# Chunk 0's convolution on VectorE and as diagonals on TensorE, eps on GpSimd, and new orders of the instruction streams

## The chip, the cores and the metric

The kernel runs on the eight cores of one Trainium2 chip. Every core works on two of the sixteen sequences (two "chunks"), with nothing exchanged between cores. The time is the device time in microseconds (us) of the slowest core. TensorE is called PE in the profile, VectorE DVE, ScalarE ACT, GpSimd POOL, and SP is the engine whose queue issues most DMAs.

## What is computed

A sequence is 256 positions by 128 channels. It goes through one Mamba layer, a small feed-forward network, and a sum over eight gated experts:

```python
x = x + mamba(layernorm(x, g1, b1))                  # attention part
#   xi, z = split(xn @ in_proj.T)                    256 + 256 channels
#   xc = silu(conv4(xi) + conv_b)                    causal, 4 taps, each channel alone
#   dt, B, C = split(xc @ x_proj.T); dt = softplus(dt @ dt_proj.T + b)
#   h_t = exp(dt*A)*h_{t-1} + dt*B*xc ; y_t = <h_t, C_t>     16 states, scan over 256 positions
#   y = (y + D*xc) * silu(z) ; return y @ out_proj.T
x = x + ffn(layernorm(x, g2, b2))                    # relu, 512 hidden
x = layernorm(x_in + x)
for e in range(8):  acc += (silu(x @ Wg[e]) * (x @ Wu[e])) @ Wd[e]
return layernorm(x + acc)
```

## The kernel before

**Layout.** Inside the Mamba part channels lie on the 128 partitions; the 256 channels are two tiles of 128, and both tiles lie side by side in a `128x512` operand. The 16 states of a chunk are 16 steps `g` (16 to 31 for chunk 1). For each step ACT computes the decay (`exps`, L660) into a bank of PSUM, POOL computes `dbx(g)` (L1074, called "w" in the tables) into one of eight slots, DVE runs `scan(g)` (L895) and then `read(g)` (L904, times C), and PE adds the slot into `ps_y` (`sum_y`, L425). For chunk 1 the first twelve reads are added by POOL into `chain` (`add`, L1083), then PE adds the chain and the last four (`sum_chain`, L434, `sum_last`, L438).

**Stages.** The prologue (layernorm, in_proj with the convolution, x_proj, dt_proj) of chunk 0 comes first and stands alone. The scans of chunk 0 follow, with chunk 1's convolution, projections and part of its decays (`aside`, kept in SBUF and brought back by `bring`, L679) beside them. Then come chunk 0's out_proj, second layernorm, feed-forward net and third layernorm (`norm2`, `ffn1`, `ffn2`, `norm3`, `turn23`, `split_x`). Then 32 steps of half an expert each: g 0 to 15 for chunk 0, beside which chunk 1's scans and feed-forward net run, and g 16 to 31 for chunk 1. Each step has `gates(g)` and `ups(g)` (six matmuls each, the weights split into a high and a low part), `silu` on ACT, `times` on DVE (L955) and `down` on PE. Weights are split by ACT (`split_hi`, L702) and POOL (`split_lo`, L1099). `x_lo` (L945, inside `split_x`) is written at the very start of each chunk's expert steps, so its two start times mark them.

**The convolution before.** The four taps are folded into in_proj's weights: `conv_row` is loaded, PE spreads it over the partitions (`spread_rows`, L349, one row of weights times ones), DVE multiplies it into four weight matrices (`scale_taps`, L854), and `conv(c, t)` (L367) runs four matmuls for each tile on shifted views of `xnT`. A float32 matmul is two passes in the profile, so it shows as two instructions.

**What sets the order.** Each engine executes its instructions strictly in the order written. The fixed parts are written out; the movable ones come from the tables `PE_AT`, `DVE_AT`, `ACT_AT`, `POOL_AT` and `SP_AT`, which give a name a place: `beside(a, b)` issues what lies in that range, so that `"add 11": 6.4` is a position, not a time. `wake(n)` (L343) issues n filler matmuls that keep PE active.

**Layernorm.** `ln_stats` has DVE take statistics (L822, L826) and add eps (L829); POOL raises to the power -0.5 (`rsqrt`, L1058); DVE normalises (L834).

## Time and profile before

| | |
|---|---|
| median of three runs | 165.05 us (164.8 to 166.18) |
| the profiled execution | 166.81 us, its longest span 165.0 us (core 5) |
| spans of the other cores | 161.8 to 163.3 us |
| busy, core 5 | PE 141.1, DVE 111.9, ACT 96.7, POOL 92.1 us |
| mean granted clock of TensorE, core 5 | 0.975 |

The profiled execution's own time is its span and 1.8 us around it, and it lies 1.76 us above the median of the three runs. The share of busy time is a mean over stages: it is high for PE because the last forty microseconds are nearly all matmuls, while other engines are full in the middle. The granted clock is in shares of 2.4 GHz: 1.00 is that level, 0.50 is 1.2 GHz. In the first microseconds the profile writes a granted clock of 1.00 although the matmuls there take the time that they take at half clock; there the duration of a row tells the level.

### The profile page before, as it was taken

The numbers are of one execution on the slowest core, as the hardware profiler recorded it, in microseconds if no ns is written. First come the engines' busy times: TensorE is split into PE (matmuls) and PEld (weight loads), VectorE is DVE, ScalarE is ACT, GpSimd is POOL, SyncE is SP. The second block draws the span as 40 slices with busy tenths as digits, with TensorE's granted clock in tenths as the row PEclk, the third lists the DMA queues.
The fourth block names the chain that finished last, engine by engine and source line by source line (L and its number), as shares of the span: only waits on it lengthen the run. The fifth ranks groups of instructions, "written<-read, shape, count | busy, mean of one in ns | idle before, by whom it ended". The sixth has DMA issues, their size and how long they took to land.

```text
span 165.0 us, 2605 instructions; the slowest of 8 cores (161.8 to 165.0 us)
## 1 busy us (share of the span) xinstructions
PE 141.1 (85%) x851; PEld 114.6 (69%) x851; DVE 111.9 (68%) x203; ACT 96.7 (59%) x183; POOL 92.1 (56%) x82
## 2 busy tenths in 40 slices
PE   5999669886666959899997989999969999999980
PEld 3378465433323849698895976787849999999970
DVE  2452489999897980889999854281365568776632
ACT  4222799999999945676546750214345745555510
POOL 3110059999968987789999999860043601000001
PEclk9999999999999996999999999999987999999998
DMA  5870069902798068517000000000000000010001
GB/s 130 200 250 2 8 61 258 279 14 66 146 303 258 0 136 245 131 64 233 21 6 0 0 0 0 6 0 0 0 0 0 4 0 0 4 32 0 2 0 36
DMA packets 11508, 11.94 MB, mean 72 GB/s; under 512 B 1214, under 2 KB 7398, under 8 KB 11495
## 3 DMA queue, kind: packets, MB, share of 16 engines
q1 hardware_dynamic: 11205, 11.68, 26.8%
q8 instruction: 7, 0.11, 0.3%
q10 hardware_dynamic: 290, 0.09, 0.2%
q14 instruction: 6, 0.05, 0.1%
HBM read 11.45 MB, written 0.33 MB: 71 GB/s over the span
## 4 chain that ended last, share of the span: by engine, by line
issue 33%; PE 26%; POOL 18%; DVE 12%; ACT 7%; DMA 2%; POOLq 1%; DVEq 0%; ACTq 0%
POOL slots L1074 8%; POOL chain L1083 6%; DVE slots L895 5%; POOL w_lo L1099 3%; ACT ps_d L660 3%; DVE slots L904 3%; PE ps_d L349 2%; PE ps_d L367 2%; PE ps_d L475 2%; PE ps_d L479 2%; DMA sg<-conv_row 2%; PE ps_d L476 1%; PE ps_d L465 1%; PE ps_y L343 1%; POOL rstd L1058 1%
## 5 line engine op out<-in xcount | busy, mean ns | idle before, releaser
L1074 POOL TENSOR_TENSOR slots<-u,b_rep 128x512 f32<-128x512 f32 x31 | 38.9, 1276 | 12.5 <-DVE b_rep L888 11.9
L895 DVE TENSOR_TENSOR_SCAN slots<-ps_d,slots 128x512 f32<-128x512 f32 (+1 forms) x33 | 38.2, 1179 | 1.5 <-ACT ps_d L660 1.0
L1058 POOL TENSOR_TENSOR rstd<-ve,minus_half 128x2 f32<-128x2 f32 x8 | 5.6, 698 | 46.1 <-DVE ve L829 46.0
L475 PE MATMUL ps_d<-x_hi,w_lo 128*128 128x256 f32 x84 | 25.7, 306 | 1.5 <-ACT x_hi L698 0.7
L714 ACT ACTIVATE sg<-ps_d 128x512 f32<-128x512 f32 x21 | 12.5, 593 | 19.4 <-PE ps_d L479 19.4
L479 PE MATMUL ps_d<-x_lo,w_hi 128*128 128x256 f32 x84 | 23.6, 281 | 0.0
L476 PE MATMUL ps_d<-x_hi,w_hi 128*128 128x256 f32 x84 | 23.5, 279 | 0.0
L955 DVE TENSOR_TENSOR hm<-sg,ps_d 128x512 f32<-128x512 f32 x21 | 14.3, 681 | 8.8 <-PE ps_d L479 7.9
L1099 POOL TENSOR_TENSOR w_lo<-w_stage,w_hi 128x1024 fp32r<-128x1024 f32 x8 | 19.0, 2372 | 2.3 <-ACT w_hi L702 2.3
L425 PE MATMUL ps_y<-slots,ident 128*128 128x512 f32 x30 | 15.3, 607 | 5.7 <-DVE slots L904 5.7
L475 PEld LDWEIGHTS ps_d<-x_hi,w_lo 128*128 128x128 f32 x84 | 16.0, 190 | 3.5 <-issue 2.1
L904 DVE TENSOR_TENSOR slots<-slots,ps_c 128x512 f32<-128x512 f32 x25 | 16.2, 673 | 3.1 <-PE ps_c L399 3.1
L476 PEld LDWEIGHTS ps_d<-x_hi,w_hi 128*128 128x128 f32 x84 | 16.0, 191 | 0.6 <-issue 0.5
L479 PEld LDWEIGHTS ps_d<-x_lo,w_hi 128*128 128x128 f32 x84 | 15.9, 190 | 0.1
L1083 POOL TENSOR_TENSOR chain<-chain,slots 128x512 f32<-128x512 f32 x12 | 15.4, 1284 | 0.9 <-DVE slots L904 0.5
L660 ACT ACTIVATE ps_d<-dt,a_neg 128x255 f32<-128x255 f32 x36 | 14.9, 459 | 0.0
L1105 POOL TENSOR_TENSOR wd_lo<-w_down,wd_hi 128x512 fp32r<-128x512 f32 x8 | 10.5, 1333 | 7.1 <-ACT wd_hi L708 7.1
L518 PE MATMUL ps_f<-hm,w_down 128*128 128x256 f32 x56 | 14.4, 378 | 0.0
L475 PE MATMUL ps_c<-x_hi,w_lo 128*128 128x256 f32 x44 | 13.5, 307 | 0.1
L714 ACT ACTIVATE sg<-ps_c 128x512 f32<-128x512 f32 x11 | 6.5, 594 | 10.6 <-PE ps_c L479 10.6
L479 PE MATMUL ps_c<-x_lo,w_hi 128*128 128x256 f32 x44 | 12.6, 286 | 0.0
L476 PE MATMUL ps_c<-x_hi,w_hi 128*128 128x256 f32 x44 | 12.5, 283 | 0.0
...
## 6 DMA issues: line engine op xcount, KB each, us to landing
...
```

The source lines that it names most:

```text
L425: mm(ps_y[:, :], ident[:, :], slot(n), start=False, stop=False).then_inc(y_summed, 1)
L475: mm(dst[:, tile(i)], w_lo[:, e, part, f], x_hi[:, c, :], start=True, stop=False)
L476: mm(dst[:, tile(i)], w_hi[:, e, part, f], x_hi[:, c, :], start=False, stop=False)
L479: last = mm(dst[:, tile(i)], w_hi[:, e, part, f], x_lo[:, c, :], start=False, stop=True)
L518: last = mm(acc, w_down[:, e, f], hm[:, p % 2, t], start=False, stop=stop)
L660: last = fn(dst[:, t, 1:L], dt[:, c, t * L + 1:(t + 1) * L], ACT.Exp, scale=a_neg[:, t, n:n + 1])
L714: fn(sg[:, p % 2, :], gate_bank(g)[:, :], ACT.Silu).then_inc(silu_ready, 1)
L895: nc.vector.tensor_tensor_scan(slot(g)[:, at], decay(g)[:, at], slot(g)[:, at], 0.0, ALU.mult, ALU.add).then_inc(scanned, 1)
L904: tt(both(slot(g)), both(slot(g)), twice(bank[:, tile(n % 2)]), ALU.mult).then_inc(read_out, 1)
L1074: tt(both(slot(g)), both(u[:, c, :]), twice(b_rep[:, q % B_RING, tile(g % 2)]), ALU.mult).then_inc(w_ready, 1)
L1083: tt(chain[:, :], chain[:, :], slot(NS + n), ALU.add).then_inc(chained, 1)
L1099: tt(w_lo[:, e, :, :], w_stage[:, e % STAGE_RING, :, :], w_hi[:, e, :, :].bitcast(F32), ALU.subtract).then_inc(w_lo_made, 1)
```

## The change

Chunk 0 no longer uses folded weights. in_proj itself is run for each tile (`in_proj`). Tile 0 is convolved on DVE (`convolve`: one multiplication and three multiply-adds straight from PSUM, into `acc`), tile 1 is copied by ACT with three zero columns ahead (`copy_in`) and convolved on PE by four diagonal matrices (`conv`), which ACT builds (`make_taps`). Chunk 1 has both tiles convolved by diagonals, after a copy of both tiles by ACT. `spread_rows`, `scale_taps` and the load of `conv_row` are gone. `split_hi 0` moves from DVE's prologue to ACT's table. eps is added by POOL. The runs of fillers are 20, 17, 6 and 24 where they were 8 and 6, 6, 2 and 20. All five tables have new numbers.

```diff
+            def in_proj(c, t, dst):
+                pe.wait_ge(win_loaded, DMA)
+                pe.wait_ge(xnT_ready, c + 1)
...
+                mm(dst, win_sb[:, blk(t)], xnT[:, c, TAPS - 1:], start=True, stop=True).then_inc(in_done, 1)
...
             def conv(c, t, dst):
+                pe.wait_ge(xin_ready, c + 1)
+                pe.wait_ge(taps_made, NT * TAPS if t == 0 else TAPS)
                 for k in range(TAPS):
-                    since(pe, wconv_made, k + 1 if c == 0 and t == 0 else 0)
-                    last = mm(dst, wconv[:, k, blk(t)], xnT[:, c, k:k + L], start=(k == 0), stop=(k == TAPS - 1))
+                    last = mm(dst, tap_diag[:, t, k, :], xin[:, t, k:k + L], start=(k == 0), stop=(k == TAPS - 1))
...
-            wake(8, ps_y)
-            spread_rows()
-            wake(6, ps_y)
+            wake(20, ps_y)
             turn1(0, ps_d[2])
             wake(4, ps_y)
-            conv(0, 0, ps_d[3][:, 0:L])
+            in_proj(0, 1, ps_d[1][:, 0:L])
+            in_proj(0, 0, ps_d[0][:, 0:L])
+            z(0, 0)
+            conv(0, 1, ps_d[1][:, 0:L])
+            z(0, 1)
             turn1(1, ps_d[2])
-            conv(0, 1, ps_c[0][:, 0:L])
-            z(0)
...
-            wake(6, ps_m)
+            wake(17, ps_m)
             turn23(1, 0, ps_e[2])
-            wake(2, ps_m)
+            wake(6, ps_m)
...
+            def make_taps(t):
+                for k in range(TAPS):
+                    fn(tap_diag[:, t, k, :], ident[:, :], ACT.Copy, scale=col("taps", t * TAPS + k)).then_inc(taps_made, 1)
...
+            def convolve(src):
+
+                dve.wait_ge(in_done, 2)
+                for k in reversed(range(TAPS)):
+                    late = TAPS - 1 - k
+                    if late == 0:
+                        ts(acc, src[:, 0:L], col("taps", k), None, ALU.mult).then_inc(acc_steps, 1)
+                    else:
+                        dve.wait_ge(acc_steps, late)
+                        nc.vector.scalar_tensor_tensor(acc[:, late:], src[:, 0:L - late], col("taps", k), acc[:, late:],
+                                                       ALU.mult, ALU.add).then_inc(acc_steps, 1)
...
-                ts(ve[:, k, c, :], mv[:, k, c, :, 1], EPS, None, ALU.add).then_inc(ln_var[k], 1)
...
+                nc.gpsimd.tensor_scalar(ve[:, k, c, :], mv[:, k, c, :, 1], EPS, None, ALU.add).then_inc(ln_eps[k], 1)
+                pool.wait_ge(ln_eps[k], c + 1)
                 tt(rstd[:, k, c, :], ve[:, k, c, :], minus_half[:, :], ALU.pow).then_inc(ln_rstd[k], 1)
```

TensorE's stream in the prologue of chunk 0, before (`idle` is the fillers' operand, `sg` holds `conv_row`, `wconv` the folded weights; a row counts matmuls, not passes):

```order
L343 MATMUL ps_y<-idle 128x256 x8
L349 MATMUL ps_d<-sg,ones 128x512 x2
L343 MATMUL ps_y<-idle 128x256 x6
L337 MATMUL ps_d<-ident,xn 128x128 x2
L343 MATMUL ps_y<-idle 128x256 x4
L367 MATMUL ps_d<-xnT,wconv 128x256 x4
L337 MATMUL ps_d<-ident,xn 128x128 x2
L367 MATMUL ps_c<-xnT,wconv 128x256 x4
L374 MATMUL ps_f<-xnT,win_sb 128x256 x2
L383 MATMUL ps_c<-xc,xproj_sb 104x256 x2
```

and the same stretch in the change (`hm` holds the copy of in_proj's output, `win_sb` the plain weights):

```order
L346 MATMUL ps_y<-idle 128x256 x20
L340 MATMUL ps_d<-ident,xn 128x128 x2
L346 MATMUL ps_y<-idle 128x256 x4
L362 MATMUL ps_d<-xnT,win_sb 128x256 x2
L373 MATMUL ps_f<-xnT,win_sb 128x256
L368 MATMUL ps_d<-hm,tap_diag 128x256 x4
L373 MATMUL ps_f<-xnT,win_sb 128x256
L340 MATMUL ps_d<-ident,xn 128x128 x2
L381 MATMUL ps_c<-xc,xproj_sb 104x256 x2
```

Ten matmuls on `xnT` become eight, the two `128x512` ones ahead of the first transposes are gone, and of the two tiles' convolutions only one is left on this engine.

ScalarE's stream at the start of chunk 0's scans, before (`ps_d<-dt,a_neg` is one tile of a decay, two make a step):

```order
L751 ACTIVATE b_rep<-ps_d3 128x512
L754 ACTIVATE ps_d3<-xnT 128x2
L660 ACTIVATE ps_d2<-dt,a_neg 128x255 x2
L660 ACTIVATE ps_d3<-dt,a_neg 128x255 x2
L660 ACTIVATE ps_d0<-dt,a_neg 128x255 x2
L660 ACTIVATE ps_d1<-dt,a_neg 128x255 x2
L702 ACTIVATE w_hi<-w_stage 128x1024
L660 ACTIVATE ps_d2<-dt,a_neg 128x255 x2
L660 ACTIVATE ps_d3<-dt,a_neg 128x255 x2
L779 ACT_TABLE_LOAD
```

and in the change:

```order
L771 ACTIVATE b_rep<-ps_d3 128x512
L774 ACTIVATE ps_d3<-xnT 128x2
L678 ACTIVATE ps_d2<-dt,a_neg 128x255 x2
L720 ACTIVATE w_hi<-w_stage 128x1024
L678 ACTIVATE ps_d3<-dt,a_neg 128x255 x2
L656 ACTIVATE hm<-ps_f 128x2x256
L678 ACTIVATE ps_d0<-dt,a_neg 128x255 x2
L678 ACTIVATE ps_d1<-dt,a_neg 128x255 x2
L720 ACTIVATE w_hi<-w_stage 128x1024
L678 ACTIVATE ps_d2<-dt,a_neg 128x255 x2
L678 ACTIVATE ps_d3<-dt,a_neg 128x255 x2
L801 ACT_TABLE_LOAD
```

Two instructions have come in among the decays: the high part of expert 0's weights (`w_hi`, which DVE made before) and the copy of in_proj's output of chunk 1.

GpSimd's stream at the end of chunk 1's scans, before:

```order
L1099 TENSOR_TENSOR w_lo<-w_stage,w_hi 128x1024
L1074 TENSOR_TENSOR slots<-u,b_rep 128x512
L1083 TENSOR_TENSOR chain<-chain,slots 128x512 x2
L1074 TENSOR_TENSOR slots<-u,b_rep 128x512
L1083 TENSOR_TENSOR chain<-chain,slots 128x512 x3
L1099 TENSOR_TENSOR w_lo<-w_stage,w_hi 128x1024
L1105 TENSOR_TENSOR wd_lo<-w_down,wd_hi 128x512 x4
```

and in the change:

```order
L1104 TENSOR_TENSOR slots<-u,b_rep 128x512
L1129 TENSOR_TENSOR w_lo<-w_stage,w_hi 128x1024 x2
L1113 TENSOR_TENSOR chain<-chain,slots 128x512 x2
L1104 TENSOR_TENSOR slots<-u,b_rep 128x512
L1135 TENSOR_TENSOR wd_lo<-w_down,wd_hi 128x512
L1104 TENSOR_TENSOR slots<-u,b_rep 128x512
L1135 TENSOR_TENSOR wd_lo<-w_down,wd_hi 128x512
```

The last two `dbx` (w 30 and w 31) now come after the last add of the chain, where they came before it, and one more `w_lo` and one `wd_lo` come ahead of w 31.

## Rows read from the trace of the kernel before

**Rows 1.** Start of `x_lo` on cores 5, 2 and 0, each under its core's span.
```profile
core 5 of [0, 1, 2, 3, 4, 5, 6, 7], span 165.0 us
L945 DVE TENSOR_TENSOR x_lo<-ps_d,x_hi x2: 416/420/425, 69.7 to 122.0; 128x256 fp32r<-128x256 f32 x2
core 2 of [0, 1, 2, 3, 4, 5, 6, 7], span 161.8 us
L945 DVE TENSOR_TENSOR x_lo<-ps_d,x_hi x2: 417/420/424, 66.5 to 118.8; 128x256 fp32r<-128x256 f32 x2
core 0 of [0, 1, 2, 3, 4, 5, 6, 7], span 162.8 us
L945 DVE TENSOR_TENSOR x_lo<-ps_d,x_hi x2: 418/421/424, 69.0 to 121.3; 128x256 fp32r<-128x256 f32 x2
```

**Rows 2.** Busy time by engine, core 5: stretch, length, PE, PEld, DVE, ACT, POOL, clock, DMA.
```profile
80.00:90.00 10.00, 8.88 (x58) 7.60 (x56) 10.00 (x13) 6.80 (x11) 9.92 (x8) 1.00 0.01 2
```

**Rows 3.** Timeline of the prologue, core 5: start, us, instruction, idle time before it.
```profile
3.92 3.75 PE L349 MATMUL ps_d<-sg,ones 1*128 1x512 f32 x4 [0.98 <-DMA sg<-conv_row]
5.06 0.60 DVE L834 TENSOR_SCALAR xn<-xf,mv,rstd 128x128 f32<-128x128 f32 x2 [0.83 <-POOL rstd L1058]
5.10 0.23 ACT L737 ACTIVATE a_neg<-a_exp_sb 128x32 f32<-128x32 f32 x1
9.53 0.57 ACT L640 ACTIVATE xnT<-ps_d,par 128x256 f32<-128x256 f32 x1 [4.20 <-PE ps_d L337]
9.99 0.68 ACT L741 ACTIVATE diag_d<-ident,par 128x128 f32<-128x128 f32 x2
10.15 3.63 PE L367 MATMUL ps_d<-xnT,wconv 128*128 128x256 f32 x8
13.83 1.89 PE L367 MATMUL ps_c<-xnT,wconv 128*128 128x256 f32 x8
14.04 0.55 DVE L848 TENSOR_SCALAR xnT<-ps_d,par 128x256 f32<-128x256 f32 x1 [2.62 <-PE ps_d L337]
17.49 0.42 DVE L872 CAST bc<-ps_c 104x256 fp32r<-104x256 f32 x1 [2.24 <-PE ps_c L383]
```

**Rows 4.** The same timeline on core 2.
```profile
9.73 2.22 PE L367 MATMUL ps_d<-xnT,wconv 128*128 128x256 f32 x8
15.66 0.42 DVE L872 CAST bc<-ps_c 104x256 fp32r<-104x256 f32 x1 [2.24 <-PE ps_c L383]
```

**Rows 5.** Timeline of chunk 0's scans, core 5.
```profile
22.97 0.57 ACT L751 ACTIVATE b_rep<-ps_d 128x512 f32<-128x512 f32 x1
26.93 1.04 ACT L702 ACTIVATE w_hi<-w_stage 128x1024 fp32r<-128x1024 f32 x1
42.54 1.22 DVE L895 TENSOR_TENSOR_SCAN slots<-ps_d,slots 128x512 f32<-128x512 f32 x1 [0.57 <-ACT ps_d L660]
```

**Rows 6.** Timeline around chunk 0's second layernorm, core 5.
```profile
54.85 2.52 POOL L1074 TENSOR_TENSOR slots<-u,b_rep 128x512 f32<-128x512 f32 x2
56.10 1.29 DVE L829 TENSOR_SCALAR ve<-mv 128x2 f32<-128x2 f32 x1
```

**Rows 7.** Busy time of PE and its clock, core 5: stretch, length, PE (instructions), clock, DMA.
```profile
62.00:64.00 2.00, 2.00 (x8) 0.50 0.88 250
```

**Rows 8.** All engines on core 2, columns as in rows 2.
```profile
58.00:68.00 10.00, 8.92 (x65) 7.60 (x65) 6.06 (x14) 7.55 (x15) 8.72 (x8) 1.00 0.53 160
```

**Rows 9.** Timeline of POOL, PE and DVE late in chunk 1's scans, core 5.
```profile
94.48 4.00 POOL L1083 TENSOR_TENSOR chain<-chain,slots 128x512 f32<-128x512 f32 x3
98.44 2.38 POOL L1099 TENSOR_TENSOR w_lo<-w_stage,w_hi 128x1024 fp32r<-128x1024 f32 x1
98.54 1.12 PE L434 MATMUL ps_y<-chain,ident 128*128 128x512 f32 x2 [0.60 <-POOL chain L1083]
106.36 0.76 DVE L913 TENSOR_TENSOR y<-ps_y,sz 128x256 f32<-128x256 f32 x2 [3.82 <-PE ps_y L438]
```

**Rows 10.** Timeline at the end of chunk 1's feed-forward net, core 5.
```profile
117.99 0.42 DVE L930 TENSOR_TENSOR x<-xs,ps_d 128x256 f32<-128x256 f32 x1 [6.03 <-PE ps_d L465]
```

More of the change, by code:

```diff
@@ L380, in x_proj @@
                 since(pe, sz_ready, NCH * c)
[L381 to L383 removed]
+                for n, t in enumerate((1, 0) if c == 0 else (0, 1)):
+                    pe.wait_ge(xc_ready, NT * c + n + 1)
+                    last = mm(dst[0:XP, 0:L], xproj_sb[:, t, :], xc[:, c, tile(t)], start=(n == 0), stop=(n == NT - 1))
                 last.then_inc(xproj_done, 1)
@@ L590, in beside @@
                         turn4(ps_y)
-            conv(1, 0, ps_f[:, 0:L])
-            conv(1, 1, ps_f[:, L:2 * L])
+            for t in range(NT):
+                in_proj(1, t, ps_f[:, tile(t)])
             for n in range(NS):
@@ L983, in _ @@
             evac1(1, ps_d[2])
-            split_hi(0)
             clean_ring()
@@ L1011, in beside @@
                         norm4_end(0, ps_y)
+                    if name == "split_hi":
+                        split_hi(*numbers)
                     if name == "split_bc":
```

116 lines of the change are left out of this document (60 added, 56 removed), and 60 rows, old and new, of tables (ACT_AT, DVE_AT, PE_AT, POOL_AT).

## The prediction

> **What bounds the kernel now.** I read four views, in this order. The spans of the cores beside the start of `x_lo` say how much of a delay in the front survives to the end. On core 5 chunk 0's expert steps begin at 69.7 us and chunk 1's at 122.0; on core 2 at 66.5 and 118.8; on core 0 at 69.0 and 121.3 [rows 1]. The distance is 52.3 us on all three: whatever makes the front later moves everything after it one for one. Core 2 is 3.2 us ahead at the first `x_lo` and 3.2 us ahead at the end (161.8 against 165.0). From the second `x_lo` to the end cores 5 and 2 need 43.0 us and core 0 needs 41.5; the change does nothing there that I can price.
>
> The busy times by engine say why the middle moves as a block: between 80 and 90 us DVE is busy all 10.00 us and POOL 9.92, PE 8.88 [rows 2]. There is no slack in which a late front could be made up, and equally none in which an early one could be lost, as long as the work of DVE and POOL is the same. Which it is: the scans, reads, adds and splits have the same counts, only other places.
>
> The timeline of the prologue says what stands in front of chunk 0. `xn` is ready at 5.66, but PE is in `spread_rows` (3.75 us for four passes) until 7.67 and then in fillers; the first transposed tile is copied at 9.53, and eight passes of the first convolution take 3.63 us, at half clock, where the next eight take 1.89. The first instruction behind x_proj, DVE's cast of `bc`, starts at 17.49 [rows 3]. On core 2 the same eight passes take 2.22 us and the cast starts at 15.66 [rows 4]. So 1.8 of core 2's 3.2 us come from here.
>
> The other 1.4 us lie between the cast and `x_lo`: 52.2 us on core 5, 50.8 on core 2 [rows 1, 3, 4]. On core 5 the granted clock is 0.50 from 62 to 64 us, in chunk 0's feed-forward net [rows 7]; on core 2 it is 1.00 all through 58 to 68 [rows 8]. PE had stood nearly still after six fillers when it fell. I take 1.4 us as the price of that fall.
>
> **1. The prologue, -5.3 us.** Chunk 0 after the change, step by step. `xn` stands at 5.66 as before: eps on POOL in place of DVE is one small operation for another. PE is only in fillers and can transpose at once, some 0.4 us, to 6.1. ACT, however, has four tap diagonals ahead of the copy: `a_neg` ends at 5.33, two diagonals took 0.68 [rows 3], so four take 1.4, to 6.7; the copy to `xnT` takes 0.57, to 7.3. in_proj is two matmuls of two passes; at full clock a pass is 0.22 us (1.73 for the eight of the second convolution without their last pass's tail) [rows 3]; both tiles stand at 8.2. Now two branches. DVE multiplies out of PSUM, as the `128x256` row of 0.55 [rows 3], then three multiply-adds that the trace doesn't have. Their bounds are 0.55, if they go like that row, and 0.61, half of the `128x512` scan of 1.22 [rows 5]; I take 0.55, so all four take 2.2 us, to 10.4. Then `xn` of chunk 1 takes 0.60 on DVE, to 11.0, and PE's transposes of it, which stand ahead of x_proj in its stream, end at 11.4. The other branch: copy by ACT to 8.7, z in between, eight passes of diagonals 1.7, to 10.4, silu twice 0.9, to 11.3. ACT's other four diagonals and `diag_d` (2.0 us) lie beside it, until 10.7, and would cost if the copy were late. x_proj takes 0.9, and the cast starts at 12.2: 17.5 - 12.2 = 5.3. The bounds: the clock. With all twenty passes on this path at half clock they would take another 4.3 us, of which 2.5 are not hidden, and the gain is 2.8. I take the full clock, since the new stream keeps PE in fillers from 1 us on without the hole ahead of `spread_rows`.
>
> The trace shows the clock at half through 10 to 13 us after a broken start [rows 3, 4]. The Trainium skill says (TensorE: Matmul & The Clock Gate, What's actually happening) that the slow level is the idle default, that sustained activity releases it, and that the moment depends on the phase of a free-running window, so it differs between cores; the trace agrees, with 3.63 us against 2.22 for the same passes. By that rule some core could stay slow a little into in_proj, and the slowest core makes the time.
>
> **2. ScalarE in chunk 0's scans, +1.4 us.** `split_hi 0` (1.04) and the copy of `128x512` (0.57) come in among the decays [rows 5], 1.6 us. ACT has one table load after another there, and at 42.54 DVE already waited 0.57 us for a decay [rows 5]; all that comes in ahead of that decay makes this wait longer. Some 0.2 is absorbed where ACT waits for z. Bounds 0 and +1.6. PE's in-order stream also holds chunk 1's `conv` until that copy is made, and `sum_y(1)` stands behind it, for which a slot of POOL waits; the slots are eight deep, so I cost this at nothing, and at up to 1 us if that cover fails. DVE loses `split_hi 0` in the prologue, where it waited anyway: nothing.
>
> **3. The second layernorm of chunk 0, -0.7 us.** DVE's addition of eps to `128x2` took 1.29 us there, and ended as POOL's pair of `dbx` did [rows 6]. With eps on POOL, DVE goes on to its scan. But POOL's `rsqrt` now has two more `dbx` ahead (2.5 us) and one `split_lo` less (2.38), so rstd itself comes little earlier. Of the 1.1 us that DVE gets back I take 0.7. Bounds -1.1 and +0.3. At the other five places on the path eps costs together +0.3: the trace has no addition of two columns on POOL, it lies between nothing and the 1.26 us that a `dbx` over 512 columns takes [rows 6], and I take it near the lower end, where two columns belong; bounds -0.3 and +2.
>
> That DVE and GpSimd stood in each other's way is what the row shows. The Trainium skill (SBUF — State Buffer, SBUF: two separate sides) calls their common port pair an exclusive lock, held for a whole instruction; the trace agrees, 1.29 us for two columns beside 0.60 for two instructions over 128 [rows 3]. The skill also advises (GPSIMD Engine Reference, Engine selection) elementwise work on VectorE and not on GpSimd, which speaks against this edit; by that rule the term would be zero or above, and the sum 0.7 us higher.
>
> **4. The clock in chunk 0's feed-forward net, -1.4 us.** 17 fillers and then 6 in place of 6 and 2 cover the stretch in which PE stood still. They cost nothing, as PE waits there for `xn` (17 are 1.8 us at 0.107 each, half of a full-clock float32 pass); if `xn` came sooner they would cost up to their own length. Price of the fall: core 5 against core 2, above. Bounds -1.4 and 0.
>
> **5. Chunk 1's scans beside the experts, -0.6 us.** POOL has the same work up to the last add: two `dbx` fewer (2 x 1.26), one `w_lo` more (2.38) [rows 6, 9]. At 98.54 PE had waited 0.60 us for that add [rows 9]. `ups(11)` and a spread of C now lie ahead of `sum_chain`, about 1.1 us of PE work that no longer separates it from the gate at 106.36 [rows 9]. Against this stands w 31, which comes a `w_lo`-free 3.8 us after the last add (two `dbx` and a `wd_lo`), plus scan and read 1.9: 5.7 us after it, where the gate came 7.9 us after. It fits with 2 us to spare. I take half of the 1.1. Bounds -2.0 and +3.0: DVE is in order, so a scan placed too early holds up `times`.
>
> **6. Chunk 1's feed-forward net, -0.8 us.** DVE waited 6.03 us for its end, at 117.99 [rows 10]. All four `ffn1` now go ahead of the first two `ffn2`, eight passes of `128x128`, 0.86 us, so that relu runs beside them. Bounds -0.9 and 0.
>
> **Sum.** -5.3 + 1.4 - 0.7 + 0.3 - 1.4 - 0.6 - 0.8 = -7.1 us. The profiled execution took 166.8 (span 165.0 and 1.8 around it), so its like would take 159.7; it lies 1.76 above the median, and the median goes from 165.05 to 157.95. I say **158.0**. A measurement of this kernel tells about 1% (1.65 us) from no change.
>
> **Rivals.** (b) The prologue is shorter but the clock isn't kept: on the slowest core it is at half through in_proj and the diagonals (gain 2.8 in place of 5.3), and it falls again in the feed-forward net (1.4): -7.1 + 2.5 + 1.4 = -3.2, 161.8. For it speaks that the slowest of eight cores counts and that each fell somewhere; against it the unbroken fillers. (c) The whole 1.1 us and the wait for the last add are won in step 5 (-2.0), and ACT's extra work hides behind DVE (0): 155.2. (d) The change moves the work and wins nothing: with DVE at 10.00 and POOL at 9.92 of 10 us [rows 2] the new orders cost in stalls what the front gains, 165. Core 2's lead, which is kept to the end, speaks against it. (e) **Slower**: w 31 is late. It stands behind the last add, a split of down weights and two `dbx`, and every one of the adds waits for a read. The gate came 7.9 us after the last add; if the adds, held by reads laid later, end more than 2.2 us late against the rest, each further us goes to the end. To lose the 7.1 us and 1.65 more it takes 11 us of such waits, about one `dbx` (1.26) at each of nine adds: 167.5. POOL has waited little there so far, which speaks against it.
>
> **How the numbers follow.** Forecast 58%, (b) 20%, (c) 10%, (d) 6%, (e) 6%. The forecast's own range is 156 to 160, from steps 1 to 3. The whole reaches down to (c) and up past (b): 155.0 to 162.7, leaving out (d), (e) and the far side of (c), 16%. Faster by over 1% (below 163.4): the first three, less their tails, 0.86. Within 1%: most of (d), 0.07. Slower: (e) and a part of (d), 0.07.
>
> **What would show it.** The cast of `bc` near 12.2 us, the multiply-adds at 0.55 each, a wait of about 2 us of DVE for a decay in place of 0.57, a clock of 1.00 through the feed-forward net, the first `x_lo` near 63.5 on the slowest core, the distance to the second `x_lo` near 51, and 43 us from there. I am wrong if that distance grows beyond 53, which would be the new orders' stalls, or if the cast comes after 14.

## The result, and the profile after

The change takes 163.39 us (median of four runs, 161.72 to 164.06), against 165.05 for the kernel before beside it (median of three, 164.80 to 166.18); the ratio is 0.986, with a 95% interval from 0.981 to 0.991. A second set of runs gave 162.5 us and 0.986 [0.981, 0.990]. Executions in the chip's slower state (a lower clock on one die, the time some per cent longer), and with them all that lie over 1.5% above the fastest of their kernel, are left out of every time, span and ratio here. Forecast were 158.0 and a range from 155.0 to 162.7: the sign was right, the gain is 2.2 us by the means in place of 7.1, and the time lies outside the range.

The time is that of the slowest core and 1.8 us around it, so two numbers are needed. Over 20 runs of before (those of the second set) the mean span of a core is 162.2 us and that of the slowest 163.4; over 8 runs of the change they are 159.2 and 161.2. The mean core gains 3.0 us and the slowest only 2.2, since the cores now lie further apart.

The spans of the cores in the profiled execution, and the start of `x_lo` on the slowest and the fastest core; they answer [rows 1]:

```profile
core 0: 159.7 us, clock 0.953
core 1: 158.8 us, clock 0.964
core 5: 157.0 us, clock 0.962
core 7: 159.9 us, clock 0.953
```
```profile
core 7 of [0, 1, 2, 3, 4, 5, 6, 7], span 159.9 us
L972 DVE TENSOR_TENSOR x_lo<-ps_d,x_hi x2: 418/421/424, 66.3 to 116.7; 128x256 fp32r<-128x256 f32 x2
core 5 of [0, 1, 2, 3, 4, 5, 6, 7], span 157.0 us
L972 DVE TENSOR_TENSOR x_lo<-ps_d,x_hi x2: 422/424/425, 65.1 to 115.5; 128x256 fp32r<-128x256 f32 x2
```

The distance between the two `x_lo` is 50.4 us on both (52.3 before), and core 7 takes 43.2 us from there. What is missing is missing ahead of the first one: 66.3, where 63.5 was forecast.

The prologue on core 7 (start, us, instruction, wait before it), which answers [rows 3, 4]:

```profile
4.54 0.22 POOL L1086 TENSOR_SCALAR ve<-mv 128x2 f32<-128x2 f32 x1 [1.88 <-DVE mv L848]
5.17 1.26 ACT L645 ACTIVATE tap_diag<-ident,par 128x128 f32<-128x128 f32 x4
6.73 0.56 ACT L641 ACTIVATE xnT<-ps_d,par 128x256 f32<-128x256 f32 x1 [0.30 <-PE ps_d L340]
7.44 1.10 PE L362 MATMUL ps_d<-xnT,win_sb 128*128 128x256 f32 x4 [0.31 <-ACT xnT L641]
8.81 1.89 PE L368 MATMUL ps_d<-hm,tap_diag 128*128 128x256 f32 x8
9.10 1.51 DVE L879 SCALAR_TENSOR_TENSOR y<-ps_d,par,y 128x255 f32<-128x255 f32 x3
12.52 0.42 DVE L899 CAST bc<-ps_c 104x256 fp32r<-104x256 f32 x1
```

But for the first, which the prediction did not time, each of these stands within 0.35 us of where the prediction put it. The copy to `xnT` does so for another reason than the one given: ScalarE's four diagonals end at 6.43 and the copy then waits 0.30 us for the transposes, since `xn` is ready at 6.20 us and not at 5.66. On core 1 in_proj takes 2.04 us where it takes 1.10 on core 7, and the cast starts at 14.3 us; cores 2 and 4 are like it. There the granted clock was 0.63 between 8 and 12 us (in_proj, then busy time of PE and its clock, core 1):

```profile
7.67 2.04 PE L362 MATMUL ps_d<-xnT,win_sb 128*128 128x256 f32 x4 [0.31 <-ACT xnT L641]
```
```profile
8.00:12.00 4.00, 4.00 (x13) 0.63 0.89 298
```

Chunk 0's scans on core 7, which answer [rows 5]; three waits or delays are new:

```profile
32.03 0.42 DVE L899 CAST bc<-ps_f 104x256 fp32r<-104x256 f32 x1 [0.71 <-PE ps_f L381]
39.79 1.22 DVE L922 TENSOR_TENSOR_SCAN slots<-ps_d,slots 128x512 f32<-128x512 f32 x1 [1.75 <-ACT ps_d L678]
44.50 2.36 POOL L1129 TENSOR_TENSOR w_lo<-w_stage,w_hi 128x1024 fp32r<-128x1024 f32 x1
45.53 1.88 DVE L907 TENSOR_TENSOR u<-dt,xc 128x512 f32<-128x512 f32 x1
51.95 0.76 DVE L940 TENSOR_TENSOR y<-ps_y,sz 128x256 f32<-128x256 f32 x2 [0.79 <-PE ps_y L427]
```

The wait for a decay is 1.75 us, as step 2 had it. But `u`, the product of dt and xc for chunk 1, takes 1.88 us where chunk 0's own, of the same shape, takes 0.69. It ends at 47.41, 0.55 us after GpSimd's `w_lo` (46.86). That is so on every core of the two profiles of the change on which `u` takes longer than 0.69 us, fourteen of sixteen: whatever GpSimd is executing when `u` starts (`w_lo` on twelve, a pair of products on two), `u` ends 0.55 us after it. Nothing in the prediction speaks of it.

The clock in the same stretch and in the feed-forward net, core 7, to be held against [rows 7, 8]:

```profile
40.00:44.00 4.00, 2.36 (x6) 0.82 0.98 259
44.00:48.00 4.00, 3.31 (x7) 0.50 0.92 234
48.00:52.00 4.00, 3.94 (x12) 0.82 0.82 212
60.00:62.00 2.00, 2.00 (x16) 1.00 0.82 162
62.00:64.00 2.00, 2.00 (x20) 1.00 0.78 220
```

It is kept through the feed-forward net here, and on fifteen of the sixteen cores of the two profiles. The exception is core 6 of the first. There VectorE waits for rstd, which stands behind four products in GpSimd's stream, and the clock then falls; its stage from gate to `x_lo` takes 17.5 us where the seven others take 14.4 (GpSimd, VectorE, then PE and its clock, core 6):

```profile
50.28 4.95 POOL L1104 TENSOR_TENSOR slots<-u,b_rep 128x512 f32<-128x512 f32 x4
56.24 0.73 DVE L854 TENSOR_SCALAR xn<-ps_d,mv,rstd 128x128 f32<-128x128 f32 x2 [1.54 <-POOL rstd L1088]
```
```profile
56.00:60.00 4.00, 2.98 (x13) 0.78 0.77 168
```

In the scans the clock of core 7 falls, as it did on five cores before (0.61 to 0.73 between 40 and 44 us there).

The places of [rows 2, 6, 9, 10], core 7: the middle, DVE beside the second layernorm, POOL's last add and the products behind it, DVE's waits for them, and the end of the feed-forward net.

```profile
80.00:90.00 10.00, 9.98 (x71) 9.15 (x71) 9.38 (x13) 6.71 (x11) 9.76 (x8) 1.00 0.32 81
```
```profile
54.32 2.31 DVE L922 TENSOR_TENSOR_SCAN slots<-ps_d,slots 128x512 f32<-128x512 f32 x2
55.02 0.22 POOL L1086 TENSOR_SCALAR ve<-mv 128x2 f32<-128x2 f32 x1
92.08 2.66 POOL L1113 TENSOR_TENSOR chain<-chain,slots 128x512 f32<-128x512 f32 x2
97.16 1.28 POOL L1104 TENSOR_TENSOR slots<-u,b_rep 128x512 f32<-128x512 f32 x1
96.08 1.22 DVE L922 TENSOR_TENSOR_SCAN slots<-ps_d,slots 128x512 f32<-128x512 f32 x1 [1.29 <-POOL slots L1104]
98.55 1.22 DVE L922 TENSOR_TENSOR_SCAN slots<-ps_d,slots 128x512 f32<-128x512 f32 x1 [0.45 <-POOL slots L1104]
101.99 0.76 DVE L940 TENSOR_TENSOR y<-ps_y,sz 128x256 f32<-128x256 f32 x2 [1.43 <-PE ps_y L436]
112.59 0.42 DVE L957 TENSOR_TENSOR x<-xs,ps_d 128x256 f32<-128x256 f32 x1 [5.23 <-PE ps_d L463]
```

The last two scans do wait for their products, the mechanism of rival (e), but for 1.29 and 0.45 us. PE is now the fullest engine of the middle.

By stage, in us, means over the eight cores of a profile (start of the cast of `bc`; from there to the first gate of y, which is chunk 0's first product of y with silu(z); to `x_lo`; to the last such product of chunk 1; to the second `x_lo`; to the end):

| | cast | to gate 0 | to x_lo | to gate 1 | to x_lo | to end |
|---|---|---|---|---|---|---|
| before | 16.8 | 36.1 | 15.8 | 37.0 | 15.3 | 42.0 |
| the change | 13.1 | 38.5 | 14.8 | 35.9 | 14.5 | 41.9 |
| the change, second profile | 12.7 | 39.1 | 14.7 | 35.8 | 14.6 | 42.2 |

So 2.4 to 3.0 us of the front's gain are lost between cast and first gate, where 1.4 was forecast. Before, that stage took 36.0 to 36.6 us on every core; now it takes 37.5 to 40.7. Three differences make up most of it, on the mean core of each profile: the wait for a decay (+1.0 and +1.1), `u` (+0.6 and +1.25), and a first gate that waits longer for PE's last sum on some cores (+0.2 and +0.3).

### The profile page after: what moved, and what is told of

It reads as the page before. It is cut to its first block, busy times and chain, and to the rows that moved or that the text cites. A ratio compares the mean times of both kernels' runs of the same rounds, so it can differ in the third digit from the quotient of the medians.

```text
span 159.9 us, 2662 instructions; the slowest of 8 cores (157.0 to 159.9 us)
## 1 busy us (share of the span) xinstructions
PE 140.6 (88%) x872; PEld 116.3 (73%) x872; DVE 110.9 (69%) x194; ACT 100.9 (63%) x194; POOL 93.8 (59%) x90
## 4 chain that ended last, share of the span: by engine, by line
PE 43%; POOL 20%; DVE 12%; issue 10%; DMA 6%; ACT 4%; SPq 1%; POOLq 1%; DVEq 0%; ACTq 0%
POOL slots L1104 5%; POOL w_lo L1129 5%; DMA b_rep<-bc_dram 4%; POOL chain L1113 4%; PE ps_d L477 4%; PE ps_d L473 4%; PE ps_f L368 3%; PE ps_d L474 3%; POOL wd_lo L1135 3%; PE ps_y L423 3%; PE ps_f L514 3%; PE ps_f L513 3%; PE ps_f L512 3%; DVE xn L854 2%; DVE slots L922 2%
## 5 line engine op out<-in xcount | busy, mean ns | idle before, releaser
L473 PE MATMUL ps_d<-x_hi,w_lo 128*128 128x256 f32 x84 | 25.2, 300 | 2.3 <-DVE hm L982 1.1
L1086 POOL TENSOR_SCALAR ve<-mv 128x2 f32<-128x2 f32 x8 | 1.7, 218 | 41.1 <-DVE mv L848 41.1
L423 PE MATMUL ps_y<-slots,ident 128*128 128x512 f32 x30 | 17.7, 692 | 3.8 <-DVE slots L931 3.8
L982 DVE TENSOR_TENSOR hm<-sg,ps_d 128x512 f32<-128x512 f32 x21 | 14.3, 681 | 7.8 <-PE ps_d L477 6.4
L931 DVE TENSOR_TENSOR slots<-slots,ps_c 128x512 f32<-128x512 f32 x25 | 16.2, 674 | 0.4 <-PE ps_c L397 0.2
L516 PE MATMUL ps_f<-hm,w_down 128*128 128x256 f32 x56 | 14.4, 378 | 0.0
L982 DVE TENSOR_TENSOR hm<-sg,ps_c 128x512 f32<-128x512 f32 x11 | 7.5, 684 | 8.4 <-PE ps_c L477 6.8
L697 ACT ACTIVATE ps_d<-dA 128x512 f32<-128x512 f32 x14 | 8.3, 599 | 6.8 <-DVE slots L922 6.7
```

The source lines that it names most:

```text
L423: mm(ps_y[:, :], ident[:, :], slot(n), start=False, stop=False).then_inc(y_summed, 1)
L473: mm(dst[:, tile(i)], w_lo[:, e, part, f], x_hi[:, c, :], start=True, stop=False)
L931: tt(both(slot(g)), both(slot(g)), twice(bank[:, tile(n % 2)]), ALU.mult).then_inc(read_out, 1)
L982: tt(hm[:, p % 2, :], sg[:, p % 2, :], up_bank(g)[:, :], ALU.mult).then_inc(hm_ready, 1)
```

## The experiments

Theory 1: the stage is longer because instructions of ScalarE and GpSimd, moved by the new orders, stand in VectorE's way. Theory 2: it is longer because TensorE's clock falls there and the sums of y come late. In the table are the ratio to before, then the mean over the runs of all cores' spans and of the slowest core's span (3 to 11 runs each, 20 of before), then from the profile the mean of cast to first gate, of `u` and of the wait for the decay.

| run | ratio | mean span | slowest | to gate 0 | u | decay |
|---|---|---|---|---|---|---|
| before | 1 | 162.2 | 163.4 | 36.1 | 0.74 | 0.62 |
| a0_after | 0.986 [0.981, 0.990] | 159.1 | 161.0 | 39.1 | 1.99 | 1.75 |
| e1_old_orders | 0.989 [0.986, 0.993] | 159.7 | 161.7 | 37.9 | 0.72 | 0.75 |
| e2_few_fillers | 0.991 [0.988, 0.995] | 160.0 | 161.9 | 39.1 | 1.89 | 1.75 |
| e3_fill_conv | 0.992 [0.989, 0.995] | 159.9 | 162.1 | 39.1 | 1.39 | 1.75 |
| e4_fill_both | 0.987 [0.984, 0.991] | 159.3 | 161.6 | 39.3 | 1.74 | 1.76 |
| e5_split_late | 0.986 [0.981, 0.991] | 158.9 | 161.3 | 38.5 | 1.85 | 1.30 |
| e6_b_first | 0.988 [0.983, 0.993] | 159.4 | 161.6 | 38.9 | 1.81 | 1.76 |
| e8_lo_early | 0.978 [0.972, 0.984] | 157.5 | 159.4 | 37.6 | 0.69 | 1.76 |
| e9_both | 0.987 [0.983, 0.992] | 159.4 | 161.5 | 37.6 | 0.97 | 1.26 |
| e10_wake26 | 0.972 [0.967, 0.978] | 157.9 | 158.9 | - | - | - |
| e11_fill_late | 0.980 [0.975, 0.985] | 157.8 | 160.1 | 38.0 | 0.72 | 1.75 |
| e12_eps_dve | 0.973 [0.968, 0.978] | 157.7 | 159.0 | 38.1 | 0.69 | 1.75 |
| e13_decay_first | 0.970 [0.965, 0.976] | 156.9 | 158.6 | 37.3 | 1.15 | 1.22 |
| e14_three | 0.967 [0.962, 0.972] | 157.0 | 158.2 | 37.4 | 1.20 | 1.18 |
| e15_b_first | 0.961 [0.955, 0.967] | 156.1 | 157.2 | 37.0 | 0.86 | 1.26 |
| e16_fill_tail | 0.968 [0.963, 0.972] | 156.8 | 158.3 | 37.4 | 1.14 | 1.17 |
| e17_all | 0.963 [0.960, 0.966] | 156.3 | 157.4 | 37.5 | 0.82 | 1.35 |

Two sets of the same kernel, the first row of the result and a0_after, differ by 0.3 us in the mean span; less than about 0.5 is not read as a difference below.

**a0_after, the change once more.** 

> The changed kernel as it is, again, beside more runs of the kernel before. Theory A (the change is worth what the two profiled executions show, 161.72 against 166.81, and the other times only scatter): 3 per cent faster, about 160.5. Theory B (the execution in which the clock of TensorE falls in other places is the usual one, and the slowest of eight cores mostly has two such falls): 1 to 1.6 per cent faster, about 163.

As Theory B had it, the change is 1.5% faster; the loss is in the same stage again.

**e1_old_orders: the new code with before's five tables**, to which the names new in the change are added:

```diff
-PE_AT = {"c 2": -39.3, "conv 1": -39.2, "c 3": -38.4, "z 1": -38,
+PE_AT = {"c 2": -39.4, "conv 1": -39.2, "c 3": -39, "z 1": -36.4,
...
-           "w 13": -41, "w 14": -25.2, "w 15": -15.5, "split_lo 2": -15.3, "w 16": -15, "add_bias": -14.6,
+           "split_lo 2": -39.39, "w 13": -39.38, "w 14": -35.7, "w 15": -12.2, "split_lo 3": -11.2, "w 16": -10.2,
```

> The change's code with the five tables of before (and chunk 1's conv, its copy and expert 0's high part put where the change has them). If the front alone gives the gain: the first bc cast near 12.5 us as in the change, and a time within 1 us of the changed kernel. If the new orders take back part of it: faster than the change by up to 2.5 us. If they give a part: slower by 1 to 3 us, most of it between the two x_lo, where the change has 50.4 us against 52.3 before.

The time is within 1 us of the change's, as for "the front alone gives the gain", but not for that reason: two effects partly cancel. The stage falls to 37.9 us, `u` is 0.72 and the decay wait 0.75: the new orders carry both. In their place VectorE waits 1.1 to 2.8 us for chunk 1's x_proj on PE on six cores. From the first to the second `x_lo` it is 52.5 us again (37.0 and 15.5), against 50.4: the new orders are worth 2.1 us there.

**e2_few_fillers: the fillers of chunk 0's feed-forward net as before.**

```diff
-            wake(17, ps_m)
+            wake(6, ps_m)
             turn23(1, 0, ps_e[2])
-            wake(6, ps_m)
+            wake(2, ps_m)
```

> The change with 6 and 2 fillers around chunk 0's first transposes of the feed-forward net, as before, in place of 17 and 6. My step 4: on most cores the granted clock is at 0.50 in that stage again, and the first x_lo comes 1.4 us later, the whole 1.0 to 1.5 us. Rival: the clock there depends on what was run long before, so nothing changes beyond 0.3 us.

The clock falls to 0.62, 0.65 and 0.73 between 60 and 64 us on three cores, which take 1.4 us more from gate to `x_lo` (15.8 against 14.4). The mean core's span is 0.8 us longer over the runs. Step 4's price of a fall held.

**e3_fill_conv and e4_fill_both: fillers in the scan stage.** e3 has the first two lines, e4 all.

```diff
+            pe.wait_ge(dt_ready, NT)
+            wake(16, ps_y)
             for n in range(NS):
                 sum_y(n)
                 beside(n - 40, n - 39)
+                if n == 9:
+                    pe.wait_ge(dt_ready, NT * NCH)
+                    wake(22, ps_f)
```

> The change with 16 fillers behind chunk 1's in_proj, where TensorE waits for the first read. In the change the 16 passes of chunk 1's diagonals took 5.41 us on core 7 at a granted clock that fell, where they take 3.7 at full clock. Theory: with the fillers they take 3.7 us, DVE's wait for x_proj (0.71) and ACT's for z (1.03) go, and the whole is 0.7 to 1.5 us faster. Rival: ACT's queue of decays and table loads ends last anyway, and nothing changes.

> The change with fillers on PE in both gaps of the scan stage: 16 behind chunk 1's in_proj and 22 after the tenth sum of y, ahead of PE's wait of 1.3 to 2.5 us for VectorE. Theory 2 (the clock falls at 40 to 52 us for want of work on PE, and the last sums of y are then late): the clock stays at 1.00 from 40 on on most cores, the wait of the first gate for PE is 0.79 on every core (up to 2.2 now), cast to first gate falls by 0.4 and the spread of the cores' spans with it, the time by 0.5 to 1. Theory 1 (the loss is ScalarE's and GpSimd's): the clock may come back and the time stays, or grows by the fillers, up to 1.

In e3 chunk 1's diagonals take 3.6 to 3.7 us on all eight cores. But in the change they had taken 5.41 on two cores only, and 3.6 to 3.8 on the others, so there was little to win, and VectorE now waits 0.3 to 1.9 us for chunk 1's x_proj on six cores where it had waited on two. The mean span is 0.7 us longer.

In e4 the clock is 1.00 on all cores from 36 to 44 us and on four to the end of the stage, and the first gate waits 0.79 us for PE on seven cores and 0.86 on one; the stage takes 39.3 us all the same. Core 4 of it never lost the clock there:

```profile
40.00:44.00 4.00, 3.20 (x15) 1.00 0.94 288
44.00:48.00 4.00, 2.22 (x6) 1.00 0.67 145
48.00:52.00 4.00, 2.56 (x10) 1.00 0.62 142
```
```profile
39.19 1.22 DVE L927 TENSOR_TENSOR_SCAN slots<-ps_d,slots 128x512 f32<-128x512 f32 x1 [1.75 <-ACT ps_d L683]
44.93 2.16 DVE L912 TENSOR_TENSOR u<-dt,xc 128x512 f32<-128x512 f32 x1
```

The wait and the long `u` are there at full clock. Theory 2 falls as the main cause.

**e5_split_late: ScalarE's rounding copies later.**

```diff
-ACT_AT = {"split_hi 0": -37.5, "copy_in 1": -36.5, "split_hi 1": -34.5,
+ACT_AT = {"copy_in 1": -36.5, "split_hi 0": -34.5,
...
-"split_hi 2": -21.5
+"split_hi 1": -21.5, "split_hi 2": -25.6
```

> One edit on the change: ScalarE's rounding copies of the experts' weights go later (the copy for expert 0 from between the 6th and the 7th pair of decays of chunk 0 to four decays on, those for experts 1 and 2 after it), so that 1.04 us of ScalarE leave the way to chunk 1's decays. Theory 1 (the scans lost time because ScalarE reaches the decay of scan 11 late: VectorE waits 1.75 us for it with the change, 0.57 to 0.64 before): that wait falls to about 0.7, the stretch from the cast to the first gate falls by 1.0 us on every core (38.5 to 39.1 now), the time by about 1. Theory 2 (the clock that falls in the scans has PE's sums arrive late): the wait falls and the sums take it back, the stretch stays within 0.4.

The decay wait falls to 0.5 to 1.0 on four cores and stays at 1.7 on four; the latter had the clock at 0.50 to 0.53 between 16 and 20 us, the others at 0.57 to 1.00, which is too close to call it the cause. But `u` stays at 0.7 to 2.6, and nothing is gained.

**e8_lo_early, run (1) of later expectations: GpSimd's low half of expert 2 two products earlier.**

```diff
-           "w 13": -41, "w 14": -25.2, "w 15": -15.5, "split_lo 2": -15.3, "w 16": -15,
+           "w 13": -41, "split_lo 2": -25.3, "w 14": -25.2, "w 15": -15.5, "w 16": -15,
```

> One edit on the change: GpSimd takes the low half of expert 2's weights (w_lo, 2.36 us) two of its products of dt*x and B earlier, into the 2.9 to 3.6 us in which it waits for rows of B, so that it no longer lies beside VectorE's product u of chunk 1. In the change's two profiles that product took 0.68 to 2.81 us, over 1.2 on 12 of 16 cores, each with a w_lo beside it; before it took 0.68 to 0.69 on 7 of 8 cores with nothing beside it. Theory 1 (the two collide): u takes 0.69 on every core, cast to first gate falls by 0.7 to 1.3 on the mean of the cores and by up to 2 on single ones, the time by about 1. Theory 2 (u is long for another reason, the clock or a late dt): u stays between 0.7 and 2.8, nothing gained.

Core 0 of it, POOL and DVE:

```profile
38.82 2.35 POOL L1129 TENSOR_TENSOR w_lo<-w_stage,w_hi 128x1024 fp32r<-128x1024 f32 x1
41.95 2.50 POOL L1104 TENSOR_TENSOR slots<-u,b_rep 128x512 f32<-128x512 f32 x2 [0.78 <-DMA b_rep<-bc_dram]
45.18 0.69 DVE L907 TENSOR_TENSOR u<-dt,xc 128x512 f32<-128x512 f32 x1
45.94 1.28 POOL L1104 TENSOR_TENSOR slots<-u,b_rep 128x512 f32<-128x512 f32 x1 [1.49 <-DVE u L907]
```

`u` takes 0.68 or 0.69 us on all eight cores, the stage 37.6, and the mean and the slowest core fall by 1.6 to 1.8 us. Only three runs stand behind that; e10, e11 and e12, which build on this run and add little of their own, have mean spans of 157.7 to 157.9, so it is 1.3 to 1.7 us. Of the some 5 us between forecast and result this one name in one table is about 1.5. Not all of it is `u`: the same move takes 2.4 us out of GpSimd's stream ahead of rstd, and the stage from gate to `x_lo` is 14.4 us on all eight cores, 0.3 less than the change's mean. With the decay wait left as it is, the stage is 1.5 us longer than before; step 2's forecast was 1.4.

The Trainium skill (SBUF — State Buffer, Who interferes with whom) has a VectorE instruction with two SBUF inputs contend with a GpSimd instruction that reads SBUF, and one with at most one SBUF input, outside the two-port modes, not. The traces agree: `u` reads dt and xc from SBUF and ends 0.55 us after `w_lo` on core 7, while the reads, which take C from PSUM, take 1.26 us for two beside GpSimd's work, and 0.67 on the mean of a core's 25, as before.

**e9_both: e5's copies, and the low half of expert 2 behind `add_bias` instead.**

```diff
-           "w 13": -41, "w 14": -25.2, "w 15": -15.5, "split_lo 2": -15.3, "w 16": -15, "add_bias": -14.6,
+           "w 13": -41, "w 14": -25.2, "w 15": -15.5, "w 16": -15, "add_bias": -14.6, "split_lo 2": -14.58,
```

> Both at once: the rounding copies later as in the run with that edit alone, and the low half of expert 2's weights behind the first product of chunk 1, since its high half is now made later. Theory 1: the decay wait near 0.7 and u at 0.69 together, cast to first gate near 37 (38.5 to 39.1 now), the time 1.5 to 2 under the change's, about 161.5. Theory 2: no more than 0.5 gained; the last sums wait for PE instead, by up to 2 us on cores where the clock has fallen.

The stage falls to 37.6 us as expected, and the next one grows from 14.8 to 16.7: on core 0 GpSimd is in four products until 54.67, and VectorE waits for rstd. On four cores, this one among them, the clock falls in the feed-forward net as well, and the stage takes 17.4 to 17.7 us.

```profile
49.70 4.97 POOL L1104 TENSOR_TENSOR slots<-u,b_rep 128x512 f32<-128x512 f32 x4
54.94 0.71 POOL L1088 TENSOR_TENSOR rstd<-ve,minus_half 128x2 f32<-128x2 f32 x1
55.68 0.73 DVE L854 TENSOR_SCALAR xn<-ps_d,mv,rstd 128x128 f32<-128x128 f32 x2 [2.07 <-POOL rstd L1088]
```

So 2.4 us of GpSimd work fit ahead of `u`, in its wait for B, and not behind it. My expectation missed that.

**e10_wake26, e11_fill_late, e12_eps_dve, e13_decay_first: one more edit each on e8.**

```diff
 e10
-            wake(20, ps_y)
+            wake(26, ps_y)
 e11
+                if n == 9:
+                    pe.wait_ge(dt_ready, NT * NCH)
+                    wake(22, ps_f)
 e12
-                last.then_inc(ln_var[k], 1)
+                last.then_inc(ln_steps[k], 1)
+                dve.wait_ge(ln_steps[k], 2 * c + 2)
+                ts(ve[:, k, c, :], mv[:, k, c, :, 1], EPS, None, ALU.add).then_inc(ln_var[k], 1)
 e13
-"split_hi 0": -37.5, "copy_in 1": -36.5, "split_hi 1": -34.5
+"copy_in 1": -36.5, "split_hi 0": -34.5
-"split_hi 2": -21.5
+"split_hi 1": -21.5, "split_hi 2": -28.7
```

> On top of the run that takes expert 2's low half earlier (1): 26 fillers at the program's start in place of 20. There the cast of chunk 0 starts at 12.1 to 12.9 us on six cores and at 14.2 and 14.3 on cores 1 and 2, where PE's 20 fillers end 1.4 us before the layernorm of x is ready and the clock is at 0.61 in the stretch 8:12. If those late casts come of that gap: no core over 13, mean cast 12.3 to 12.5 (12.9 now), the slowest core and the time 0.5 to 1 less. If they come of x's landing alone, or six fillers more hold back the turn on cores where x is early (20 fillers end 0.48 us ahead of it there): mean cast 12.9 or more, time same or 0.3 more.

Read for this are the profiles of e14 to e17, below, which have the same 26 fillers. With 20 fillers 27 of the 104 cores of thirteen profiles have their cast after 13.5 us (13.7 to 14.7), with 26 none of 32 in four, the latest at 13.1 and the mean at 12.6. That the fillers cure it is shown. Whether the gap ahead of the first transposes is what does the harm isn't: with 20 fillers in_proj took 1.7 to 2.05 us on the 27 late cores, behind gaps of 0.59 to 1.89 us, and 1.10 on the other 77, behind gaps of 0.26 to 1.62. Long gaps make it likelier (13 of 25 cores with a gap of 1.2 us or more were late, 14 of 79 with a shorter one), but no length decides it, and with 26 fillers none was late behind gaps of up to 1.24. The fillers' number may count as well as the gap. PE on core 1 of a0, then on core 6 of e6:

```profile
6.49 0.44 PE L340 MATMUL ps_d<-ident,xn 128*128 128x128 f32 x2 [1.62 <-DVE xn L854]
7.68 1.10 PE L362 MATMUL ps_d<-xnT,win_sb 128*128 128x256 f32 x4 [0.31 <-ACT xnT L641]
```
```profile
6.16 0.69 PE L340 MATMUL ps_d<-ident,xn 128*128 128x128 f32 x2 [0.66 <-DVE xn L854]
7.59 2.05 PE L362 MATMUL ps_d<-xnT,win_sb 128*128 128x256 f32 x4
```

In e10's own runs the mean core gains nothing, the slowest 0.5 us, at the edge of scatter.

> On top of run (1): 22 fillers on PE after the tenth sum of y in chunk 0, and none elsewhere. If the clock's fall between 40 and 52 us still costs once GpSimd is out of the way (one core of eight in run (1) waits 1.60 us for the last sum, the others 0.79): all eight at 0.79, clock 1.00 from 44 on, time 0.2 to 0.4 less. If it costs nothing more, or the fillers only move the fall: same time within 0.3, cast to first gate still 37.4.

Two cores wait 1.37 and 1.38 us at the gate, the stage takes 38.0, and the time is not less. With e4: the clock in the scans costs no more than some tenths.

> On top of run (1): eps is added by VectorE again, as before the change, in all four layernorms. GpSimd's eps takes 0.22 us and a hand-over of 0.08 behind it in the change, VectorE's addition took a step of its own with a wait. If GpSimd's addition is a gain at the front (step 1 of the prediction): the cast moves back by 0.2 to 0.3, the time by 0.3 to 0.5 more. If the longer queue on GpSimd costs as much in the later layernorms (step 3's +0.3): no difference over 0.2.

The stage to the first `x_lo` is 0.5 us longer (14.9), that to the second 0.3 shorter (14.2), the time the same: both halves of step 3 are there and nearly cancel. At the front nothing moves: the cast is at 12.1 to 12.3 us on the seven cores that aren't late.

> On top of run (1): ScalarE's three rounding copies of weights one place later, the third (expert 2) right behind the decay of scan 11, so that no copy of 1.04 us lies between chunk 1's conv and that decay beyond what chunk 0's own decays need, and its low half can still fill GpSimd's gap. Theory 1 (the decay wait of 1.75 us on VectorE is ScalarE's queue): the wait is near 1.0 on cores whose clock holds, as in the run with the copies late, u stays at 0.69, cast to first gate 36.7 to 37.0 (37.4 to 38.2 now), time 0.5 less. Theory 2 (the wait is for PE's conv and x_proj of chunk 1, with ScalarE idle ahead of them): the wait stays 1.75, a wait of ScalarE for PE takes the place of the copy, time same.

The wait is 0.98 or 0.99 on five cores, the stage 37.3 and down to 36.4, the mean span 0.5 us less. Core 6, ACT and DVE: the copy now stands behind the decay that VectorE waits for.

```profile
38.25 0.87 ACT L678 ACTIVATE ps_d<-dt,a_neg 128x255 f32<-128x255 f32 x2
39.06 1.04 ACT L720 ACTIVATE w_hi<-w_stage 128x1024 fp32r<-128x1024 f32 x1
39.16 1.22 DVE L922 TENSOR_TENSOR_SCAN slots<-ps_d,slots 128x512 f32<-128x512 f32 x1 [0.99 <-ACT ps_d L678]
```

Where VectorE comes sooner it meets GpSimd's products of dt*x and B: `u` takes 1.4 to 2.15 us on four cores.

**e14_three to e17_all, and e6_b_first.** e14 is e8, e10 and e13 together. e15 to e17 add to it, and e6 is the first of these edits on the change alone:

```diff
 e6, e15 and e17
-"b 3": 3.4, "down 1": 3.5, "down 2": 3.8, "down 3": 3.85,
+"b 3": 3.4, "down 1": 3.5, "down 2": 7.61, "down 3": 7.62,
 e16 and e17
                     if name == "turn_x":
+                        wake(8, ps_d[1])
```

> Three edits together on the change: expert 2's low half earlier on GpSimd, ScalarE's rounding copies behind the decay of scan 11, and 26 fillers at the start. Theory (three costs of different places, each on the way): they add up, mean cast 12.5, cast to first gate 37.2, mean of the cores' spans near 156.5, time 159.5 to 160.2. Rival (they share one cause, the state of the clock): no better than the best of the single runs, 160.4 to 160.9.

> The three edits, and two loads of down weights behind B's rows 4 to 6 on the sync engine's queue in place of ahead of them. If GpSimd's wait for B's rows is what puts its products beside VectorE's u of chunk 1 (1.4 to 2.15 us on four of eight cores in the run with the decay first, each with a product of dt*x and B beside it): the products come earlier, u takes 0.69 on all cores, cast to first gate falls to 36.7 to 37.0, time 0.3 to 0.5 less. If the wait is for the later rows (7 and 8), which stand behind expert 3's loads: no change, or a collision with another product.

> The three edits, and 8 fillers on PE ahead of the transpose of chunk 1's last layernorm input, in the 0.9 us in which PE waits for VectorE there. If that gap is what starts the clock's fall at 116 to 124 us (five cores of eight in the run with 26 fillers, three of eight before the change): fewer than two cores of eight fall, second x_lo to end at 41.5 on them in place of 43.2, time 0.8 to 1.2 less, since the slowest core is nearly always one of them. If the fall is decided by the whole stretch of work before: falls as often, time same.

> All five edits on the change: expert 2's low half earlier, ScalarE's rounding copies behind the decay of scan 11, 26 fillers at the start, two loads of down weights behind B's rows, 8 fillers ahead of the last transpose. If they add: no core with 43 us from the second x_lo to the end, mean of the cores' spans near 155.9, the slowest near 156.9, time 158.4 to 159.0. If the fillers at the end only gain what chance had given: 159 to 159.5.

> The change with one edit alone: two loads of down weights behind B's rows 4 to 6. GpSimd's waits for rows (1.66, 0.63 and 1.53 us on core 7 of the change) fall, but w_lo of expert 2 still stands ahead of the product that needs u. If the meeting of w_lo and u is the cost: it only comes earlier, ends before u starts on some cores, the time 0 to 0.8 less. If rows of B are the cost in themselves: 0.5 to 1 less with u unchanged.

The three edits give 160.1 us. That they add isn't shown: e13, with two of them, had 160.5 and a mean span of 156.9 against 157.0. B's rows ahead of two loads of down weights bring `u` from 1.20 to 0.86 us and the mean span from 157.0 to 156.1: 159.0 us, 0.961 [0.955, 0.967] of before and some 4 us below the change (e17, at 0.963, isn't told apart from it). Alone (e6) the same edit gives nothing, as `u` still waits out `w_lo` on seven of eight cores and a pair of products on the eighth. That points to the meeting, though `u` is 0.3 of the 0.9 us and the rest isn't placed. In e16 and e17 none of 16 cores takes 43 us from the second `x_lo` to the end, where 47 of 120 cores in the other profiles of the change and its variants did (3 of the 16 of e14 and e15, which differ from them by these fillers alone); the clock stays at 1.00 (core 0 of e16, 116 to 120 us; on core 7 of the change it was 0.71):

```profile
112.00:116.00 4.00, 3.32 (x22) 1.00 0.00 0
116.00:120.00 4.00, 4.00 (x36) 1.00 0.01 4
```

Yet their times, 160.0 and 159.3, are not below 160.1 and 159.0. The spans and clocks of the runs narrow this down. In five of e14's six runs the slowest core had a mean granted clock of 0.954 to 0.967, in five of e16's six one of 0.975 to 0.988. So in e16 the slowest core is no longer one whose clock fell late, but one that is late for another reason: in its profile core 5, the slowest, takes 39.2 us for chunk 0's scans where the others take 37.0 to 37.3, with `u` at 2.00 and a wait of 2.25 us at the first gate. That the same holds in the other runs is likely and not shown, so why the times don't follow stays open in part.

## Why the prediction was wrong, step by step

Two steps failed: step 2 in its mechanism, step 1 in its size.

**Step 1, the prologue (-5.3).** The new path is as long as forecast, and on core 7 the cast stands 0.3 us from the forecast, partly by luck (`xn` came 0.5 us late and ScalarE's diagonals were done 0.3 us early). The size was taken against core 5's 17.49, the latest of the eight casts; the mean was 16.8, and the change's are 13.1 and 12.7. So 3.6 to 4.0 us on the mean core: half of the 1.5 that are missing is this base, the other half that the mean cast comes at 12.9 and not at 12.2. The bound for half clock (a gain of 2.8) nearly came true on three of eight cores (cast at 14.2 to 14.3, beyond the 14 that I had named as a sign of being wrong) and on one of eight in the second profile, as rival (b) had it; 26 fillers in place of 20 took it away. I had said that the fillers leave no hole; there was one of 0.5 to 1.6 us between them and `xn`.

**Step 2, ScalarE in chunk 0's scans (+1.4).** The term itself is right: 0.62 to 1.75 us at the decay. But the stage costs +2.4 to +3.0, above the upper bound. What was left out is GpSimd's `w_lo` beside `u` (+0.6 and +1.25 in the two profiles, and about 1.5 us of time by e8, with what the same move frees ahead of rstd). I had said that the scans and splits have "the same counts, only other places" and looked for what the places do only at ScalarE, although step 3 of the same prediction holds a VectorE instruction that waited beside GpSimd's. The cost of up to 1 us for sum_y shows as 0.2 to 0.3 on the mean (five gates of sixteen wait 1.0 to 2.2 in place of 0.79).

**Step 3 (-0.7, +0.3).** By e12 -0.5 and +0.3. GpSimd's addition takes 0.22 us. Size and sign right. What it left out is that rstd itself can be what VectorE waits for: 1.54 us on core 6, 1.30 on one core of the second profile.

**Step 4 (-1.4).** Right where the clock had fallen: 16.1 to 16.2 before, 14.4 after, with step 3 in it. Two of the eight cores had not lost it (14.3 and 14.7), and core 6 of the change lost it behind rstd (17.5), so the mean gains 1.05 for both steps where 2.1 were forecast.

**Steps 5 and 6 (-0.6, -0.8).** 37.0 to 35.9 and 15.3 to 14.5 us: -1.1 and -0.8, better than forecast. Rival (e)'s waits came to 1.7 us and did not keep step 5 from its gain.

**The sum.** On the mean core of the profiles: -3.8 (cast) +2.7 (scans) -1.05 -1.9 = -4.05 in place of -7.1. The missing 3.05 are 1.5 of step 1, 1.3 of step 2 and 1.05 of steps 3 and 4 around the feed-forward net, less 0.8 that the stages behind gave beyond the forecast. Before's profile lay 0.8 us above its runs in the mean span, the change's two 0.3 below theirs, which makes it -3.0 in the runs. The slowest core loses 0.8 more, since the spread of the cores grew from 1.2 to 2.0 us above the mean. A sum worked out on the slowest core of one profile took a late cast, a fallen clock and a high run together as if every run's slowest core had them. I had corrected the base for that but not the terms.

**The rivals.** (b) came nearest in time (161.8) with half its mechanism: the clock wasn't kept in the prologue of some cores, but it was in the feed-forward net of all but one. (c) and (e) did not come (nine products of 1.26 us, less the 2.2 to spare, would have made (e) 167.1 and not 167.5); (d)'s stalls were there, 2.7 us with step 2's own, but in chunk 0's scans and not in the full middle.
